# Macaron block (FFN, sparse attention, FFN) on eight cores: order of the first loads, warming matmuls and a new order table

## The chip, the cores and the metric

The kernel runs on the 8 cores of one Trainium2 chip. Each core computes one of the 8 sequences of the batch; the cores don't exchange anything. The time is that of the device in microseconds (us), of the slowest core. Lower is better.

## The reference, cut to what matters

```python
def ffn(x, W_r, W_k, W_v, mu_r, mu_k):            # x: 1024 tokens x 256 channels, per sequence
    x_prev = shift_by_one_token(x)
    xr = mu_r * x + (1 - mu_r) * x_prev
    xk = mu_k * x + (1 - mu_k) * x_prev
    r = sigmoid(xr @ W_r.T)
    return r * (square(relu(xk @ W_k.T)) @ W_v.T)

def attn(x, ...):                                  # 16 heads of 16 channels
    q, k, v = split(x @ qkv_w.T + qkv_b)
    # a query looks at 40 offsets only: 0..32 and 48, 64, 96, 128, 192, 256, 384 tokens back
    logit[o] = (q . k[n - o]) / 4 * (1 + q . scale_embed[o]) + pos_bias[o]
    p = softmax over the 40 offsets
    out = sum_o p[o] * v[n - o] * if_gain
    return out * sigmoid(x @ gate_w.T + gate_b) @ out_w.T + out_b

x = x + 0.5 * ffn(layernorm(x))
x = x + attn(layernorm(x))
x = x + 0.5 * ffn(layernorm(x))
```

All of it is float32. The same FFN weights serve both FFNs.

## The kernel before, in words

A sequence is cut into 8 tiles of 128 tokens (t = 0 to 7). Each tile goes through three stages: the first FFN (names begin with `f0_`), the attention, and the second FFN (`f1_`). Every stage is cut into parts, and each part is a function that puts its instructions on one engine. A part of the FFN is, in the order of its data: `stats` (DVE, L408 to L412: mean and variance), `nrm` (POOL, L572 and L574: reciprocal deviation and shift), `norm` (ACT, L654), `T` (PE, L798: two transposes of the tile into `psX`), `xT` (ACT, L666: four activations that write `other`, the part of the previous token), `mix` (DVE, L439: four operations that write `xk` and `xr`), `kr` (PE: 8 matmul instructions of the k projection, L820, and 4 of the r projection, L823), `act` (ACT, L675 to L680: relu, tanh, square), `v` (PE, L834: the third projection) and `end` (DVE, L448 and L451).

In the attention, `a_T` transposes, `qk` (L840) and `vg` (L861) project q, k, v and the gate; `V` (DVE, L469) writes the values of a tile. `scores` (PE, L883 to L889) computes the 33 near offsets for all heads; ACT copies them out (`ssb`), SP stores them to DRAM (`sstore`, L376) and loads them back turned into token order (`near`, four DMAs, L385), and `mult` (DVE, L486) takes them up. The next tile's `scores` writes the same part of PSUM and waits for that `mult`. `vstore` (SP, L339) stores the values of a tile to DRAM, `vload` (SP, L352 and L355) loads them back moved by 48, 64 and 96 tokens. The probabilities take a similar way through DRAM (`pstore` on ACT's queue, `pload` on SP's), and `pv` (PE, L944) and `out` (PE, L963) end the attention.

What each engine does in which order is set by the table `PLACES`: one number for each part and tile. Every engine sorts its parts by their numbers and goes through them in that order, with semaphores between the engines. An engine never takes a later part while an earlier one waits. SP sorts `vstore`, `vload`, `pload`, `sstore`, `near` and the final stores in the same way.

Two things stand outside the table. The loads at the start are issued by SP in the order of the code: x of tile 0, `first` (a unit matrix and the mixing factors), W_k and W_r together (512 KB), x of tile 1 (128 KB), W_v, x of tiles 2 and 3, x of tiles 4 to 7, then the attention's weights. And the PE has warming matmuls, which multiply zeros and whose result nobody reads (`warm_up`, L974; each is two matmul instructions in the trace): 9 of them at the start, 6 behind `f0_T` of tile 0 and 6 behind `f0_T` of tile 1.

`psX` holds one transposed tile. A `T` or `a_T` therefore waits until the transposed tile before it has been read: `f0_T` of tile 1 waits for `f0_mix` of tile 0 (`wait_x_free`).

## Time and profile before

| | |
|---|---|
| median of 3 runs | 188.53 us (187.25 to 190.74) |
| the profiled execution | 181.61 us |
| its span, slowest core (core 2) | 179.8 us |
| spans of the 8 cores | 175.6 to 179.8 us |
| busy: PE | 153.9 us (86%) |
| busy: DVE | 131.4 us (73%) |
| busy: POOL | 108.5 us (60%) |
| busy: ACT | 100.1 us (56%) |
| the chain that ended last | PE 50%, DMA 15%, DVE 14%, ACT 8%, issue 7% |

The span goes from the first to the last instruction on a core. The profiled execution is 1.8 us longer than the span of its slowest core, and 6.9 us shorter than the median of the runs. All rows below are of core 2 unless they say otherwise. Times in a timeline are us from the start of the span.

### The profile page before, as it was taken

To read this page: it belongs to the slowest core of one execution; us is meant where nothing else is said; L and a number is where in the kernel's file an instruction comes from. 1 tells how busy PE (TensorE), PEld (TensorE's weight loads), DVE (VectorE), ACT (ScalarE), POOL (GpSimd) and SP (SyncE) were. 2 spreads that over 40 slices of the span, in tenths; PEclk is the share of its full clock that TensorE was granted. 3 is DMA by queue.
4 is the path that set the end of the run, shared out by engine and by line. 5 is a ranking of instruction groups with operands and counts; after the bars stand their busy time and mean duration, and the time that the engine had idled before them with its cause. 6 is when DMAs were issued, how large, how long until landed. Compare 5 with 4: busy or idle time off the path is not lost.

```text
span 179.8 us, 4558 instructions; the slowest of 8 cores (175.6 to 179.8 us)
## 1 busy us (share of the span) xinstructions
PE 153.9 (86%) x1658; PEld 117.3 (65%) x1658; DVE 131.4 (73%) x294; ACT 100.1 (56%) x281; POOL 108.5 (60%) x116
## 2 busy tenths in 40 slices
PE   7849896999999768999598899999759499899992
PEld 7739774997878636667376658647427465669771
DVE  6074596833785798898799965999995599597443
ACT  2322967699764589438249346746571252164940
POOL 7142059598929939935999987599967003631100
PEclk9999999999999996999999999999988999999999
DMA  5998220002424947692976778647969557421011
GB/s 111 155 374 311 106 108 14 0 0 103 143 86 165 172 42 233 165 156 72 185 241 176 88 217 171 60 168 176 210 132 121 142 165 109 120 84 33 0 58 58
DMA packets 46237, 23.51 MB, mean 131 GB/s; under 512 B 35944, under 2 KB 41672, under 8 KB 46088
## 3 DMA queue, kind: packets, MB, share of 16 engines
q1 hardware_dynamic: 12296, 21.07, 40.5%
q10 hardware_dynamic: 33920, 2.16, 14.1%
q8 instruction: 13, 0.21, 0.5%
q14 instruction: 8, 0.07, 0.1%
HBM read 13.49 MB, written 9.73 MB: 129 GB/s over the span
## 4 chain that ended last, share of the span: by engine, by line
PE 50%; DMA 15%; DVE 14%; ACT 8%; issue 7%; SPq 2%; POOL 1%; ACTq 0%; DVEq 0%; POOLq 0%
DMA scores<-ssb 7%; PE psQ L840 6%; PE psK L834 5%; PE psK L820 5%; PE psV L944 5%; PE psK L823 4%; DMA lg<-scores 4%; DMA X<-x 4%; PE psV L861 3%; PE psF L914 3%; PE psV L840 3%; PE psX L798 3%; PE psS L902 2%; PE psQ L963 2%; PE psS L889 2%
## 5 line engine op out<-in xcount | busy, mean ns | idle before, releaser
L597 POOL TENSOR_TENSOR prod<-kT,qT 128x512 f32<-128x512 f32 (+1 forms) x24 | 37.8, 1605 | 11.6 <-ACT qT L702 4.7
L610 POOL TENSOR_TENSOR fpv<-Vm,ex 128x512 f32<-128x512 f32 x16 | 18.9, 1200 | 16.3 <-DVE ftok L539 16.3
L572 POOL TENSOR_TENSOR f_rstd<-f_mv,mhalf 128x1 f32<-128x1 f32 x16 | 11.1, 697 | 25.5 <-DVE f_mv L412 25.5
L666 ACT ACTIVATE other<-psX,nmu 128x128 f32<-128x128 f32 x64 | 18.3, 373 | 5.6 <-PE psX L798 5.5
L719 ACT ACTIVATE kbd<-kT,few_sb 128x256 f32<-128x256 f32 x32 | 18.7, 769 | 0.2
L820 PE MATMUL psK<-xk,w 128*128 128x128 f32 x128 | 18.1, 287 | 0.0
L654 ACT ACTIVATE f_xn<-X,f_shift,f_rstd 128x256 f32<-128x256 f32 x16 | 9.7, 605 | 14.9 <-POOL f_shift L574 14.9
L439 DVE SCALAR_TENSOR_TENSOR xk<-psX,first_sb,other 128x128 f32<-128x128 f32 x32 | 9.7, 344 | 11.0 <-ACT other L666 10.9
L944 PE MATMUL psV<-pk,vp 128*32 128x128 f32 x256 | 17.5, 399 | 0.0
L834 PE MATMUL psK<-w,ka 128*128 128x256 f32 x64 | 16.6, 384 | 1.0 <-ACT ka L680 1.0
L820 PEld LDWEIGHTS psK<-xk,w 128*128 128x128 f32 x128 | 16.6, 200 | 1.0 <-issue 0.7
L823 PE MATMUL psK<-w,xr 128*128 128x256 f32 x64 | 16.6, 382 | 0.0
L840 PE MATMUL psQ<-a_xT,w 128*128 128x128 f32 x128 | 16.0, 278 | 0.6 <-DVE X L553 0.6
L840 PEld LDWEIGHTS psQ<-a_xT,w 128*128 128x128 f32 x128 | 14.9, 192 | 1.5 <-issue 1.4
L610 POOL TENSOR_TENSOR fpv<-V,ex 128x768 f32<-128x768 f32 x8 | 13.7, 1715 | 0.0
L834 PEld LDWEIGHTS psK<-w,ka 128*128 128x128 f32 x64 | 11.4, 190 | 3.5 <-ACT th L677 2.1
L675 ACT ACTIVATE kr<-psK 128x256 f32<-128x256 f32 x16 | 6.4, 398 | 12.8 <-PE psK L823 12.8
L798 PE MATMUL psX<-first_sb,f_xn 128*128 128x128 f32 x32 | 6.9, 299 | 6.9 <-ACT f_xn L654 5.8
L749 ACT ACTIVATE ssb<-psS 128x512 f32<-128x512 f32 x16 | 8.7, 599 | 7.1 <-PE psS L889 7.0
L486 DVE SCALAR_TENSOR_TENSOR lg<-psS,lg 128x320 f32<-128x320 f32 x16 | 7.1, 484 | 6.8 <-DMA lg<-scores 5.4
L823 PEld LDWEIGHTS psK<-w,xr 128*128 128x128 f32 x64 | 11.2, 195 | 0.8
L770 ACT ACTIVATE ex<-ex 128x640 f32<-128x640 f32 x8 | 6.0, 746 | 10.2 <-DVE ex L510 10.2
(85 smaller groups left out, 364.0 us busy)
## 6 DMA issues: line engine op xcount, KB each, us to landing
scores<-ssb SPq DMA_DIRECT2D x8, 512.0 KB, 2.9
...
lg<-scores SPq DMA_DIRECT2D x32, 66.0 KB, 2.2
...
probabilities<-pk SPq DMA_DIRECT2D x2, 512.0 KB
...
```

The lines of the kernel that those rows point to most:

```text
L439: last = nc.vector.scalar_tensor_tensor(dst[:, f, t % 2, ch, :], psX[:, 0, ch * P:(ch + 1) * P], mu[:, ch:ch + 1], other[:, i, ch, t * P:( ...
L572: nc.gpsimd.tensor_tensor(rstd, mv[:, 1:2], mhalf[:, :], ALU.pow).then_inc(S[who + "_rstd"], 1)
L597: last = nc.gpsimd.tensor_tensor(prod[:, :, k:k + n, :], keys, qT[:, t % 2, :, :].unsqueeze(2) .to_broadcast([P, DC, n, P]), ALU.mult)
L610: last = nc.gpsimd.tensor_tensor(fpv[:, k:k + n, :].rearrange("p o (h d) -> p o h d", d=HD), src.rearrange("p o (h d) -> p o h d", d=HD), ...
L666: last = nc.scalar.activation(other[:, i, ch, 1 + t * P:1 + (t + 1) * P], psX[:, 0, ch * P:(ch + 1) * P], ACT.Copy, scale=nmu[:, i, ch:ch ...
L719: last = nc.scalar.activation(kbd[:, t % 2, :, :, h], kT[:, :, PAD + t * P:PAD + (t + 1) * P], ACT.Copy, scale=mask4[:, h:h + 1])
L798: last = nc.tensor.transpose(psX[:, 0, ch * P:(ch + 1) * P], x[:, ch * P:(ch + 1) * P], ident)
L820: nc.tensor.matmul(psK[:, t % 2, 0, e * P:(e + 1) * P], wk[:, ch, e * P:(e + 1) * P], xk[:, f, par, ch, :], start=(ch == 0), stop=(ch == D ...
L823: last = nc.tensor.matmul(psK[:, t % 2, 1, :], xr[:, f, par, ch, :], wr[:, ch, :], start=(ch == 0), stop=(ch == DC - 1))
L834: last = nc.tensor.matmul(psK[:, t % 2, 0, :], ka[:, f, t % 2, ch, :], wv[:, ch, :], start=(ch == 0), stop=(ch == DC - 1))
L840: last = nc.tensor.matmul(dst, w4[:, ch, col:col + P], a_xT[:, t % 2, ch, :], start=(ch == 0), stop=(ch == DC - 1))
L944: nc.tensor.matmul(psV[rows_out, ch, :], vp[:, t % 3, g, a, :], pk[:, t % 2, :, 2 * g + a], start=False, stop=False, skip_group_check=True)
```

## The change

It has four parts.

1. x of tile 1 is loaded in front of the FFN weights.
2. W_k and W_r come as two loads of 256 KB with a semaphore each; `kr` of tile 0 waits for W_k ahead of its k matmuls and for W_r ahead of its r matmuls.
3. The warming matmuls are 11 at the start (9 before), 7 behind `f0_T` of tile 0 (6 before) and 2 behind `f0_T` of tile 1 (6 before).
4. All numbers of `PLACES` are new, and with them the order on every engine.

```diff
 PLACES = {
...
-    "f0_T": (1.342, 4.755, 11.399, 18.441, 21.926, 26.126, 33.215, 36.084),
+    "f0_T": (-9.327, -6.351, 15.066, 18.998, 22.317, 26.160, 32.574, 36.869),
...
             load_x(0)
             sp.dma_start(first[:, :], c["first"]).then_inc(S["first_loaded"], 16)
-            sp.dma_start(w3[:, 0:2, :, :], c["w_ffn"][:, 0:2, :, :]).then_inc(S["wkr_loaded"], 16)
             load_x(1)
+            sp.dma_start(w3[:, 0, :, :], c["w_ffn"][:, 0, :, :]).then_inc(S["wk_loaded"], 16)
+            sp.dma_start(w3[:, 1, :, :], c["w_ffn"][:, 1, :, :]).then_inc(S["wr_loaded"], 16)
             sp.dma_start(w3[:, 2, :, :], c["w_ffn"][:, 2, :, :]).then_inc(S["wv_loaded"], 16)
...
                 if t == 0:
-                    pe.wait_ge(S["wkr_loaded"], 16)
+                    pe.wait_ge(S["wk_loaded"], 16)
...
+                if t == 0:
+                    pe.wait_ge(S["wr_loaded"], 16)
                 for ch in range(DC):
                     last = nc.tensor.matmul(psK[:, t % 2, 1, :], xr[:, f, par, ch, :], wr[:, ch, :],
...
             pe.wait_ge(S["still_zero"], 1)
-            warm_up(9)
+            warm_up(11)
...
                 if part == "f0_T" and t < 2:
-                    warm_up(6)
+                    warm_up(7 if t == 0 else 2)
```

The PE's order at the start of the program, before. L974 are the warming matmuls, L798 the transposes `T`, L820 and L823 the two halves of `kr`, L834 is `v`.

```order
L974 MATMUL psF<-still 128x128 x9
L798 MATMUL psX<-first_sb,f_xn 128x128 x2
L974 MATMUL psF<-still 128x128 x6
L798 MATMUL psX<-first_sb,f_xn 128x128 x2
L974 MATMUL psF<-still 128x128 x6
L820 MATMUL psK<-xk,w 128x128 x4
L823 MATMUL psK<-w,xr 128x256 x2
L798 MATMUL psX<-first_sb,f_xn 128x128 x2
L820 MATMUL psK<-xk,w 128x128 x4
L823 MATMUL psK<-w,xr 128x256 x2
L834 MATMUL psK<-w,ka 128x256 x2
```

The same place now (the lines have moved: L977 warming, L799 `T`, L821 and L826 `kr`, L837 `v`).

```order
L977 MATMUL psF<-still 128x128 x11
L799 MATMUL psX<-first_sb,f_xn 128x128 x2
L977 MATMUL psF<-still 128x128 x7
L799 MATMUL psX<-first_sb,f_xn 128x128 x2
L977 MATMUL psF<-still 128x128 x2
L821 MATMUL psK<-xk,w 128x128 x4
L826 MATMUL psK<-w,xr 128x256 x2
L837 MATMUL psK<-w,ka 128x256 x2
L821 MATMUL psK<-xk,w 128x128 x4
L826 MATMUL psK<-w,xr 128x256 x2
L799 MATMUL psX<-first_sb,f_xn 128x128 x4
```

`v` of tile 0 now stands ahead of `kr` of tile 1, and the transpose of tile 2 behind it. From there up to `qk` of tile 0 the PE has the same parts in both orders.

SP's order in the attention, before: from the store of tile 2's scores up to that of tile 3. L376 is `sstore`, L352 and L355 `vload`, L385 `near`, L366 and L368 `pload`, L339 `vstore`.

```order
L376 DMA scores<-ssb 128x1024
L352 DMA Vm<-values 128x2x256
L355 DMA Vm<-values 128x256
L385 DMA lg<-scores 32x528 x4
L366 DMA pk<-probabilities 32x1024 x3
L366 DMA pk<-probabilities 32x512
L368 DMA pk_before<-probabilities 32x512
L339 DMA values<-V 128x256
L376 DMA scores<-ssb 128x1024
```

The same stretch now (`sstore` L377, `vstore` L340, `vload` L353 and L356, `near` L386, `pload` L367 and L369).

```order
L377 DMA scores<-ssb 128x1024
L340 DMA values<-V 128x256
L353 DMA Vm<-values 128x2x256
L356 DMA Vm<-values 128x256
L386 DMA lg<-scores 32x528 x4
L367 DMA pk<-probabilities 32x1024 x3
L367 DMA pk<-probabilities 32x512
L369 DMA pk_before<-probabilities 32x512
L377 DMA scores<-ssb 128x1024
```

`vstore` of tile 3, which waits for `V` of tile 3 on DVE, has moved from behind `near` of tile 2 to in front of it. In the same way `vload` of tiles 1 and 3 now stands ahead of `near` of the same tile. On DVE, `V` of tile 3 has moved from behind `sum` and `a_stats` of the softmax of tile 1 to right behind `ftok` of tile 0.

## Rows read from the trace of the kernel before

**Rows 1.** Spans and mean granted clock of three of the cores.

```profile
core 1: 179.5 us, clock 0.981
core 2: 179.8 us, clock 0.981
...
core 4: 176.1 us, clock 0.990
```

**Rows 2.** Stretches (start:end, length), busy us, granted clock, DMA share, GB/s.

```profile
0.00:12.00 12.00, 7.46 (x33) 6.90 (x33) 5.45 (x21) 3.62 (x7) 4.98 (x11) 1.00 0.76 188
...
30.00:60.00 30.00, 30.00 (x301) 25.50 (x301) 18.51 (x44) 21.27 (x63) 23.76 (x26) 1.00 0.26 82
60.00:90.00 30.00, 23.84 (x318) 16.35 (x316) 25.29 (x40) 19.86 (x52) 22.07 (x19) 0.94 0.76 147
90.00:120.00 30.00, 27.89 (x400) 20.07 (x404) 25.93 (x45) 17.75 (x50) 25.81 (x21) 1.00 0.70 165
120.00:150.00 30.00, 24.01 (x299) 16.51 (x292) 25.33 (x46) 15.37 (x46) 16.68 (x15) 0.94 0.79 153
```

**Rows 3.** Timeline, first 31 us: start, us, instructions [idle before, released by].

```profile
1.63 0.42 SPq L318 DMA_DIRECT2D w<-w_ffn  x1
...
6.08 0.66 PE L798 MATMUL psX<-first_sb,f_xn 128*128 128x128 f32 x2 [0.83 <-ACT f_xn L654]
...
6.78 1.14 ACT L666 ACTIVATE other<-psX,nmu 128x128 f32<-128x128 f32 x4 [0.84 <-PE psX L798]
...
9.44 0.43 DVE L408 BATCH_NORM_STATS2 f_st<-X 128x6 f32<-128x256 f32 x1 [5.07 <-DMA X<-x]
...
10.74 0.60 DVE L439 SCALAR_TENSOR_TENSOR xr<-psX,first_sb,other 128x128 f32<-128x128 f32 x2
...
11.97 0.69 PE L798 MATMUL psX<-first_sb,f_xn 128*128 128x128 f32 x2 [2.67 <-ACT f_xn L654]
...
12.45 2.77 PE L974 MATMUL psF<-still 128*128 128x128 f32 x12
...
15.01 1.92 PE L820 MATMUL psK<-xk,w 128*128 128x128 f32 x8
...
17.97 1.06 PE L820 MATMUL psK<-xk,w 128*128 128x128 f32 x8
...
18.50 0.42 ACT L680 ACTIVATE ka<-kr 128x256 f32<-128x256 f32 x1
...
19.73 1.03 PE L834 MATMUL psK<-w,ka 128*128 128x256 f32 x4
...
30.13 1.06 PE L840 MATMUL psQ<-a_xT,w 128*128 128x128 f32 x8
```

**Rows 4.** Timelines of other cores: first core 1, then core 4 twice.

```profile
10.17 0.43 DVE L408 BATCH_NORM_STATS2 f_st<-X 128x6 f32<-128x256 f32 x1 [5.83 <-DMA X<-x]
...
7.66 0.43 DVE L408 BATCH_NORM_STATS2 f_st<-X 128x6 f32<-128x256 f32 x1 [3.18 <-DMA X<-x]
...
13.22 1.26 PE L820 MATMUL psK<-xk,w 128*128 128x128 f32 x8
```

**Rows 5.** DMA issues: count, KB each, us from issue to landing.

```profile
lg<-scores SPq DMA_DIRECT2D x32, 66.0 KB, 2.2
...
w<-w_ffn SPq DMA_DIRECT2D x1, 512.0 KB, 5.3
...
first_sb<-first SPq DMA_DIRECT2D x1, 66.0 KB, 2.7
```

**Rows 6.** Timeline around `near` of tile 2 (SP) and DVE's parts beside it.

```profile
69.37 1.71 SPq L385 DMA_DIRECT2D lg<-scores  x4
...
68.14 1.38 DVE L539 TENSOR_TENSOR ftok<-fpv 128x256 f32<-128x256 f32 x1
...
72.29 0.42 DVE L469 TENSOR_TENSOR V<-psV,few_sb 128x256 f32<-128x256 f32 x1 [0.87 <-PE psV L840]
...
73.91 0.89 DVE L486 SCALAR_TENSOR_TENSOR lg<-psS,lg 128x320 f32<-128x320 f32 x2 [0.17 <-PE psS L902]
```

More of the change, by code:

```diff
@@ new lines @@
+    "mask": (30.019, 36.103, 41.286),
+    "k": (30.159, 39.868, 47.205, 60.317, 74.205, 86.022, 99.676, 109.306),
+    "V": (30.327, 42.400, 57.243, 60.610, 80.177, 94.207, 111.080, 120.390),
+    "kbd": (30.907, 44.434, 54.925, 63.260, 78.517, 88.522, 100.865, 109.488),
+    "near": (32.088, 50.592, 62.124, 73.318, 88.151, 99.166, 111.105, 124.144),
+    "scores": (33.119, 46.666, 57.822, 72.800, 79.297, 93.437, 106.378, 120.338),
+    "gate": (34.770, 44.632, 57.880, 69.078, 79.964, 91.767, 112.015, 121.705),
@@ new lines @@
+    "vstore": (35.748, 36.941, 53.545, 61.751, 85.944, 99.574, 113.452, 127.973),
+    "prod": (35.784, 40.233, 48.725, 64.893, 71.357, 90.884, 100.037, 111.954),
+    "ob": (36.001, 42.825, 45.562, 48.714, 64.036, 105.377, 127.995, 168.117),
+    "far": (36.195, 44.565, 63.171, 71.763, 81.139, 93.453, 106.613, 123.633),
+    "ssb": (38.032, 45.464, 57.891, 72.357, 79.088, 93.873, 108.946, 117.395),
+    "vp": (41.462, 76.454, 80.427, 101.479, 108.283, 123.689, 144.955, 145.518),
+    "fsb": (43.837, 48.083, 67.337, 73.163, 80.609, 98.523, 112.365, 122.924),
@@ new lines @@
+    "flg": (43.870, 49.476, 70.527, 78.237, 89.381, 105.208, 113.102, 131.058),
+    "farT": (43.938, 48.842, 64.101, 73.848, 89.042, 103.003, 109.639, 124.035),
+    "mult": (44.150, 54.237, 66.704, 79.605, 91.477, 102.689, 115.368, 130.857),
+    "qs": (44.178, 49.881, 66.491, 72.970, 82.405, 99.111, 109.600, 128.772),
+    "bias": (44.677, 55.986, 67.602, 79.841, 92.531, 105.273, 119.282, 131.052),
+    "mx": (45.124, 56.080, 67.774, 84.220, 95.782, 108.769, 121.013, 133.778),
+    "vload": (45.720, 48.040, 61.847, 72.836, 97.432, 104.542, 115.103, 137.925),
@@ new lines @@
+    "sub": (47.565, 59.505, 72.380, 86.110, 95.830, 111.417, 122.834, 134.383),
+    "exp": (47.911, 58.539, 72.548, 84.289, 99.031, 114.566, 123.328, 133.171),
+    "sum": (49.672, 61.973, 73.802, 89.062, 97.905, 116.841, 124.613, 134.871),
+    "rcp": (49.734, 65.382, 75.914, 89.686, 98.364, 118.723, 127.421, 135.021),
+    "pstore": (52.021, 68.475, 78.989, 90.416, 107.040, 116.417, 131.782, 140.102),
+    "p": (52.471, 65.417, 77.100, 91.007, 98.455, 118.986, 127.470, 136.530),
+    "fpv": (52.903, 67.103, 72.088, 92.493, 107.124, 116.524, 136.981, 143.813),
@@ L147 @@
+    "ftok": (60.561, 73.705, 88.116, 103.423, 112.334, 127.994, 138.093, 143.124),
+    "pload": (70.013, 78.310, 90.402, 103.778, 113.563, 125.801, 145.872, 153.498),
[3 rows of a table added]
+    "out": (78.756, 90.296, 99.865, 121.142, 132.695, 140.117, 147.424, 155.800),
+    "x_att": (82.470, 92.540, 99.714, 121.409, 136.686, 139.886, 150.814, 153.323),
[10 rows of a table added]
 }
```

50 lines of the change are left out of this document (8 added, 42 removed), and 48 rows, old and new, of the table PLACES.

## The prediction

> **What bounds the kernel now.** I read the spans of the cores first, then busy time by stretch, then the timeline of the start, and last the timeline around SP's queue in the attention.
>
> The spans differ by core: 176.1 us on core 4, 179.5 and 179.8 us on cores 1 and 2, with nearly the same clock [rows 1]. The work is the same on all. What differs is when x of tile 1 arrives: DVE takes it up at 7.66 us on core 4, and at 10.17 and 9.44 us on cores 1 and 2 [rows 3, 4]. So tile 1 comes 2.1 us later on these two (9.8 against 7.7), and they end 3.5 us later. A delay in the first 10 us is thus not absorbed on the way; it arrives at the end in full or more.
>
> The stretches say why. In the first 12 us the PE is busy for 7.46 us, mostly with warming matmuls. From 30 to 60 us it is busy all 30.00 us: whoever reaches this stretch earlier leaves it earlier. From 60 to 150 us it is busy for 75.7 of 90 us (23.84 + 27.89 + 24.01), with DVE at 25 to 26 of 30 in each third, so there the engines hand over to one another and no engine is full [rows 2].
>
> The timeline of the start shows the chain on core 2. ACT has written `other` of tile 0 at 7.92 (6.78 + 1.14), so `mix` of tile 0 could begin. But DVE has the statistics of tile 1 in front of it and sits idle for 5.07 us until the DMA of x lands, at 9.44. `mix` ends at 11.34, the transpose of tile 1 starts at 11.97, 12 warming instructions follow at 12.45, and only then, at 15.01, the first real matmuls: 1.92 us for 8 of them, where the next 8 of the same kind take 1.06 (17.97). `qk` of tile 0 starts at 30.13 [rows 3].
>
> **The change part by part.** *Load order.* x of tile 1 moves into the place where the 512 KB load was issued, at 1.63. Its landing isn't in the trace; the bounds are the 2.7 us of the 66 KB load issued just ahead, and the 5.3 us of the 512 KB load issued at this very place [rows 3, 5]. That gives 4.3 to 6.9; I take 4.7, nearer to the small load since 128 KB is twice 66. DVE then has the statistics behind it when `other` of tile 0 is done. From statistics to transpose the way is 2.53 us (9.44 to 11.97) [rows 3], so a landing up to 6.6 costs nothing, and one at 6.9 costs 0.3.
>
> `mix` of tile 0 starts at 7.92 and takes some 1.1 us (two pairs of operations, of which the second is the row of 0.60 us). It ends at about 9.1 instead of 11.34. The transpose of tile 1, which waits for it, starts at 9.1.
>
> *Warming matmuls.* The 4 extra instructions at the start take 0.9 us (12 took 2.77, start to start about 0.214), against 0.83 us of idle PE in front of the first transpose [rows 3]: nothing. The ones behind tile 0's transpose fill a wait: 14 x 0.214 = 3.0 us from about 6.6 is 9.6 at the lower clock, half of that at the higher, against 9.1. So 0 to 0.5. Behind tile 1's transpose 4 instructions stand instead of 12: 0.48 us for the transpose (11.97 to 12.45) and 0.86 instead of 2.56. The first real matmul comes at about 10.5 to 10.9 at the lower clock, 9.8 at the higher; before it was 15.01.
>
> *Two weight loads.* In the old order 706 KB (x, `first`, both weights) had landed at 6.93 on core 2, and 834 KB at 9.44 [rows 3, 5]. In the new one W_k is complete after 578 KB and W_r after 834 KB, so at the latest at 6.9 and 9.4 plus the 0.42 of one more issue. They are needed at about 10.5 and, behind the k matmuls, at 11.4 or later. Nothing waits; without this cover the price would be their lateness, one for one. All later loads are issued 0.42 later; x of tiles 2 and 3 has the same bytes ahead as before and is needed only for the transpose of tile 2, at about 17.
>
> *Order up to `qk` of tile 0.* `v` of tile 0 now stands ahead of `kr` of tile 1, so the PE waits for ACT in between. From the first real matmul to the end of ACT's square it took 3.91 us (15.01 to 18.92) [rows 3]. `v` can start at 10.6 + 3.9 = 14.5, and `kr` of tile 1 some 0.9 later (1.03 with the tail that overlaps), 15.4, against 17.97. The lead has shrunk to 2.6 us here. From there to `qk` the PE has the same parts but one, which took 12.2 us before (17.97 to 30.13). It is now paced by `psX`: transpose, four activations (1.14), `mix` (1.1) and hops of 0.3 make 2.75 us a tile; two such rounds behind `kr` of tile 1 (1.76, from 17.97 to the start of the next part at 19.73), then `kr` of tile 3, `v` of tile 2 and the attention's first transpose with its copy (1.76, 0.9 and some 0.6) are 10.5 us. `qk` comes at 25.9 to 26.0: 4.1 us earlier. Had the first matmuls run at the higher clock (0.86 us less by the two rows of 8, and 0.4 for their r half, and 0.7 at the warming), it would be 6 us. The bounds are 2.6 us (the old 12.2 us again) and 6.
>
> The Trainium skill, page "TensorE: Matmul & The Clock Gate", section "What's actually happening", says that the moment at which the clock rises varies from run to run, and that the ramp is worth under 1% of a typical span and shouldn't be fitted to. By it the sum should stay at the lower clock's 4.1 and give 184.4. This trace has both levels in its first two `kr`, 1.92 and 1.06 us.
>
> *From there on.* The PE is full from 30 to 60 us, so the lead is carried. A check from the other side: core 4 starts its first real matmul at 13.22 [rows 4] and ends at 176.1. All cores would now start at about 10.6, since x no longer decides; core 4 would end at 176.1 - 2.6 = 173.5, and a core that is a little slower from the same start at 174 to 175. Between 175.7 (179.8 - 4.1) and 173.5 I take 174.9, a gain of 4.9 us.
>
> *The rest of the table.* From 60 us on parts change places by one to three on PE, up to ten on ACT. I cost this at nothing, with bounds: the gain is at most the 14.3 us that the PE is idle from 60 to 150, and the loss is the SP rival below.
>
> **Sum.** 179.8 - 4.9 = 174.9 us of span, 176.7 for the profiled execution (181.61). The median of the runs is 188.53; I take the same 4.9 off: 183.6 us, 2.6% less.
>
> **The rivals.** *The lead is carried, the rest is neutral* (183.6; 181.5 to 185.8). For it: the three cores and the full PE from 30 to 60.
>
> *The middle gains too.* The new order puts `v` of tiles 1 to 3 of the second FFN ahead of `pv`, and `near` of tile 0 ahead of `vstore`. If a fifth of the 14.3 us idle goes, 3 us more: 180.6. Against it: DVE is at 25 of 30 us there already, so gaps can't close by much.
>
> *Part of it is given back.* The lead meets waits that don't move with it: the DMA's round trips in a stretch where its share is 0.70 to 0.79 [rows 2]. If 1 to 4 us are lost: about 186.
>
> *Slower than before: SP's queue.* `vstore` of tile 3 now stands ahead of `near` of tile 2, and waits for `V` of tile 3. Before, `near` was issued at 69.37 and `V` ended at 72.71 [rows 6]. If `V` keeps its time, the four loads wait for it, for the store's issue and two of `vload` (1.3): they go out at 74.0, land some 4 us later (1.7 to issue, 2.2 to land [rows 5]), and `mult`, which started at 73.91, starts at 78: 4.1 us later, with `scores` of tile 3 behind it. `vload` ahead of `near` at tiles 1 and 3 costs 0.9 each. That is 5.9 against a lead of 4.9: 189.5. It decides from the point where `V` of tile 3 comes more than 4 us behind the landing of the stored scores. Against it: `V` has moved up on DVE to right behind `ftok`, which ended at 69.52, so it would end at 69.9 and `mult` be late by 1.3.
>
> **How the numbers follow.** The chances are 0.50 for the lead alone, 0.17 for a gain in the middle, 0.22 for part given back, 0.11 for SP's queue. About 2% is what a measurement of this kernel can tell from no change; 2% off is 184.8. Of the first 0.37 lies below that and 0.13 within; the second is all faster; the third is all within; of the fourth 0.08 lies above +2% (if it recurs at more tiles) and 0.03 within. So 0.54 faster, 0.38 same, 0.08 slower. The range is 179.5 to 188.0: it holds the first three cases, and leaves out the fourth and the far end of the second. The likeliest case's own is 181.5 to 185.8.
>
> **What would show it.** Right: on every core DVE's statistics of tile 1 lie before 7 us without idle time of several us in front; the first L821 at 10 to 11 us; `qk` of tile 0 at 25 to 27.5; the PE full in the 30 us behind it; spans of the cores within 2 us of one another. Wrong: a wait of `kr` for its weights, a start of L821 after 12, `mult` idle for `lg<-scores` at tile 2, or PE idle time between 60 and 150 us well above 14.3 us. The prediction fails if the lead at `qk` is there and the end isn't earlier, or if the first matmuls still wait for a load.

## The result and the profile after

| | before | after |
|---|---|---|
| median of the runs | 185.94 us (20 runs) | 186.28 us (20 runs) |
| ratio after / before | | 1.0141, 95% interval 1.0096 to 1.0186 |
| profiled execution | 181.61 us | 185.04 us |
| spans of the 8 cores | 175.6 to 179.8 us | 178.6 to 183.2 us |
| busy: PE, DVE | 153.9, 131.4 us | 154.2, 133.9 us |
| chain: PE, DMA | 50%, 15% | 59%, 7% |

The ratio is formed from undisturbed executions alone (12 of the 20 here, 2 to 6 of an experiment's kernel), while the medians, and the columns of equal clock further down, are over all executions, so they can differ. The changed kernel is 1.4% slower. That is within the 2% of "no change", but on the other side than forecast: 183.6 us had been said against 188.53, a ratio of 0.974.

Spans and granted clock of cores 0, 1, 2 and 4 after, to set beside [rows 1]:

```profile
core 0: 179.8 us, clock 0.981
core 1: 182.1 us, clock 0.972
core 2: 182.6 us, clock 0.972
...
core 4: 183.2 us, clock 0.951
```

The granted clock differs by core, and the cores with the lower clock are by and large the longer ones (178.6 and 179.8 us at 0.981, 183.2 at 0.951). So cores are compared below at the same clock. That is a comparison and not a cause: a PE that waits more may also be granted less, and a loss of that kind it would not show.

The stretches of core 2 after, with the columns of [rows 2]:

```profile
0.00:12.00 12.00, 9.29 (x56) 8.51 (x56) 6.41 (x24) 5.15 (x13) 6.96 (x13) 1.00 0.77 198
30.00:60.00 30.00, 27.41 (x277) 22.82 (x276) 18.52 (x41) 20.95 (x61) 23.94 (x24) 1.00 0.29 90
60.00:90.00 30.00, 24.50 (x330) 17.32 (x328) 25.91 (x40) 18.36 (x50) 23.54 (x19) 0.94 0.81 149
90.00:120.00 30.00, 24.78 (x343) 17.62 (x340) 23.20 (x43) 18.83 (x51) 21.68 (x18) 1.00 0.79 161
120.00:150.00 30.00, 24.47 (x329) 16.43 (x330) 24.93 (x43) 11.74 (x35) 16.29 (x16) 0.94 0.59 128
```

The PE does more in the first 12 us (9.29 against 7.46). From 30 to 60 us it is no longer full: 27.41 against 30.00. From 60 to 150 us it is idle for 16.2 us (90 less 73.75) against 14.3.

The idle time between 30 and 60 us is a single wait. Core 2's first wait of the PE behind 30 us, after and then before:

```profile
53.72 0.44 PE L925 MATMUL psF<-first_sb,fsb 128*128 128x128 f32 x2 [2.59 <-ACT fsb L757]
```

```profile
61.71 0.44 PE L798 MATMUL psX<-first_sb,a_xn 128*128 128x128 f32 x2 [1.14 <-ACT a_xn L686]
```

After, all eight cores have the same 27.41 us of PE work from 30 to 60 us, whether they came early or late. Before, the wait of 1.14 us lies just outside that stretch on core 2; on cores 0, 3, 4 and 6, whose `qk` of tile 0 came at 27.6 to 28.4 us, it lies inside, and they have 28.86.

The start on core 2 after, from its timeline, beside [rows 3]:

```profile
4.74 0.43 DVE L409 BATCH_NORM_STATS2 f_st<-X 128x6 f32<-128x256 f32 x1 [0.49 <-DMA X<-x]
...
9.54 1.06 PE L821 MATMUL psK<-xk,w 128*128 128x128 f32 x8
10.44 1.03 PE L826 MATMUL psK<-w,xr 128*128 128x256 f32 x4
...
13.54 1.05 PE L821 MATMUL psK<-xk,w 128*128 128x128 f32 x8
...
18.16 0.41 PE L799 MATMUL psX<-first_sb,f_xn 128*128 128x128 f32 x2 [2.48 <-DVE xr L440]
...
19.68 1.91 PE L821 MATMUL psK<-xk,w 128*128 128x128 f32 x8
...
27.17 0.41 PE L799 MATMUL psX<-first_sb,f_xn 128*128 128x128 f32 x2 [0.56 <-ACT a_xT L695]
27.41 0.83 PE L843 MATMUL psQ<-a_xT,w 128*128 128x128 f32 x6
```

The head does what the change says: statistics of tile 1 at 4.74 us (before 9.44), first real matmul at 9.54 (before 15.01) and at the higher clock. That is a lead of 5.5 us. At `qk` of tile 0 it is 2.7 us (27.41 against 30.13), on core 0 1.7 (26.1 against 27.8), on core 4 0.5 (27.1 against 27.6), by the medians of the eight cores 1.5 (27.2 against 28.7).

**A loop in the middle.** `mult` of a tile frees PSUM for the next tile's `scores`; ACT copies them out (`ssb`), SP stores 512 KB, loads them back with four transfers, and the next `mult` can start. Nothing in that chain runs ahead. From the timelines of core 0 before (SP's, PE's, ACT's and DVE's rows put together), tile 2 to tile 3:

```profile
71.00 0.89 DVE L486 SCALAR_TENSOR_TENSOR lg<-psS,lg 128x320 f32<-128x320 f32 x2 [0.22 <-DMA lg<-scores]
...
72.03 0.31 PE L883 MATMUL psS<-kbd,qT 64*32 64x128 f32 x2 [0.82 <-DVE lg L486]
...
73.33 1.09 ACT L749 ACTIVATE ssb<-psS 128x512 f32<-128x512 f32 x2 [1.15 <-PE psS L889]
...
74.44 0.34 SPq L376 DMA_DIRECT2D scores<-ssb  x1
...
78.86 1.87 SPq L385 DMA_DIRECT2D lg<-scores  x4
...
82.35 0.90 DVE L486 SCALAR_TENSOR_TENSOR lg<-psS,lg 128x320 f32<-128x320 f32 x2 [0.45 <-ACT lg L763]
```

The same round on core 0 after:

```profile
71.28 2.34 PE L843 MATMUL psQ<-a_xT,w 128*128 128x128 f32 x16
71.40 0.89 DVE L487 SCALAR_TENSOR_TENSOR lg<-psS,lg 128x320 f32<-128x320 f32 x2 [2.29 <-PE psS L905]
...
73.55 1.07 PE L917 MATMUL psF<-prod,late_sb 128*32 128x256 f32 x16
74.55 0.31 PE L886 MATMUL psS<-kbd,qT 64*32 64x128 f32 x2
...
75.87 1.09 ACT L750 ACTIVATE ssb<-psS 128x512 f32<-128x512 f32 x2 [3.59 <-PE psS L892]
...
76.98 0.34 SPq L377 DMA_DIRECT2D scores<-ssb  x1
...
80.57 1.76 SPq L386 DMA_DIRECT2D lg<-scores  x4
...
84.86 0.91 DVE L487 SCALAR_TENSOR_TENSOR lg<-psS,lg 128x320 f32<-128x320 f32 x2 [0.84 <-DMA lg<-scores]
```

Before, `scores` of tile 3 begins 1.03 us behind `mult` of tile 2. After, `qk` of tile 4 (2.34 us) and `far` of tile 3 (1.07) run ahead of it, and it begins 3.15 us behind. SP and DVE then run as late: the round takes 13.46 us instead of 11.35. Only `qk` has changed places with `scores` (69.171 and 72.800 in the new table, 74.794 and 70.072 in the old). `far` stands ahead of `scores` in both orders, but before it had been run by the time of `mult`, as `qk` did not yet stand in front of it. The two rows on core 0 before:

```profile
70.15 1.07 PE L914 MATMUL psF<-prod,late_sb 128*32 128x256 f32 x16
...
76.58 2.05 PE L840 MATMUL psQ<-a_xT,w 128*128 128x128 f32 x16
```

Such legs, start to start, summed over the seven rounds from tile 0 to tile 7 (each leg the median over the eight cores of the profiled execution), in us. The last column is the cost in time at equal clock, the mean of the three columns of the table in the next section.

| kernel | mult to scores | scores to store | store to loads | loads to mult | sum | cost |
|---|---|---|---|---|---|---|
| before | 12.5 | 18.0 | 27.0 | 33.5 | 91.0 | 0 |
| after | 14.6 | 18.9 | 25.8 | 34.0 | 93.3 | +2.4 |
| `new_order_old_head` | 14.5 | 18.9 | 27.1 | 34.0 | 94.5 | +6.3 |
| `new_fix_tile7` | 12.0 | 20.3 | 27.3 | 35.2 | 94.8 | +2.1 |
| `new_fix_both` | 12.3 | 20.0 | 30.3 | 35.1 | 97.7 | +1.3 |
| `new_order_near_first` | 16.6 | 18.3 | 27.2 | 33.8 | 96.0 | +3.0 |
| `tile1_first_again` | 12.1 | 18.0 | 28.5 | 34.7 | 93.4 | -1.5 |
| `before_short_loop` | 11.3 | 17.1 | 26.7 | 34.2 | 89.3 | -2.1 |
| `before_short_loop_2` | 11.2 | 17.4 | 27.5 | 35.8 | 92.0 | -1.1 |
| `tile1_first_short_loop_2` | 11.3 | 17.1 | 26.6 | 37.3 | 92.2 | -2.0 |
| `new_order_short_loop` | 9.7 | 19.2 | 29.6 | 34.6 | 93.1 | +0.4 |

Two thirds of the loop are the two legs that hold the transfers, with the waits in them (60.5 of 91.0 before). The new table lengthens the legs of PE and ACT by 2.9 us (33.4 against 30.5).

The sum is nothing but the time from `mult` of tile 0 to that of tile 7. It grows too when only the first of them comes earlier, and it is of one execution with its own clock. So it doesn't rank the kernels (97.7 costs 1.3 us, 94.5 costs 6.3), and it doesn't show that the loop sets the time. The legs of PE and ACT alone follow the cost better: 28.4 to 28.9 us cost -2.1 to +0.4, 30.2 to 30.5 cost -1.5 to 0, and 32.3 to 34.9 cost +1.3 and more. The experiments have to decide.

Behind the loop there is a second loss. From `mult` of tile 7 to the end it takes 38.5 us before and 40.5 after (medians of the cores). Ahead of the loop nothing is lost: `mult` of tile 0 starts 19.4 us behind `qk` of tile 0 on every core before and 19.6 on every core after.

### The profile page after: what moved, and what is told of

It reads as the page before. It is cut to its first block, busy times and chain, and to the rows that moved or that the text cites. A ratio compares the mean times of both kernels' runs of the same rounds, so it can differ in the third digit from the quotient of the medians.

```text
span 183.2 us, 4555 instructions; the slowest of 8 cores (178.6 to 183.2 us)
## 1 busy us (share of the span) xinstructions
PE 154.2 (84%) x1656; PEld 117.7 (64%) x1656; DVE 133.9 (73%) x294; ACT 99.7 (54%) x281; POOL 107.1 (58%) x116
## 3 DMA queue, kind: packets, MB, share of 16 engines
q10 hardware_dynamic: 33920, 2.16, 14.2%
## 4 chain that ended last, share of the span: by engine, by line
PE 59%; DVE 12%; ACT 11%; issue 7%; DMA 7%; SPq 1%; POOL 1%; ACTq 0%; POOLq 0%; DVEq 0%
PE psQ L843 8%; PE psV L947 8%; PE psK L837 7%; PE psK L821 7%; PE psK L826 6%; DMA X<-x 3%; PE psV L953 3%; PE psF L917 3%; PE psX L799 3%; PE psS L892 3%; PE psS L905 2%; DVE lg L497 2%; DMA scores<-ssb 2%; ACT kbd L720 2%; ACT ssb L750 2%
## 5 line engine op out<-in xcount | busy, mean ns | idle before, releaser
L598 POOL TENSOR_TENSOR prod<-kT,qT 128x512 f32<-128x512 f32 (+1 forms) x24 | 36.3, 1542 | 16.3 <-ACT kT L708 6.8
L611 POOL TENSOR_TENSOR fpv<-Vm,ex 128x512 f32<-128x512 f32 x16 | 18.7, 1192 | 18.9 <-DVE ftok L540 16.0
L573 POOL TENSOR_TENSOR f_rstd<-f_mv,mhalf 128x1 f32<-128x1 f32 x16 | 9.5, 596 | 26.0 <-DVE f_mv L413 26.0
L837 PE MATMUL psK<-w,ka 128*128 128x256 f32 x64 | 18.0, 406 | 5.5 <-ACT ka L681 5.4
L667 ACT ACTIVATE other<-psX,nmu 128x128 f32<-128x128 f32 x64 | 18.3, 376 | 7.8 <-PE psX L799 7.7
L843 PE MATMUL psQ<-a_xT,w 128*128 128x128 f32 x128 | 17.8, 298 | 1.9 <-DVE X L554 1.9
L843 PEld LDWEIGHTS psQ<-a_xT,w 128*128 128x128 f32 x128 | 16.7, 210 | 3.1 <-issue 3.1
L821 PE MATMUL psK<-xk,w 128*128 128x128 f32 x128 | 18.0, 286 | 0.0
L821 PEld LDWEIGHTS psK<-xk,w 128*128 128x128 f32 x128 | 17.0, 200 | 1.0 <-issue 0.4
L837 PEld LDWEIGHTS psK<-w,ka 128*128 128x128 f32 x64 | 11.6, 198 | 9.1 <-ACT th L678 5.8
L826 PE MATMUL psK<-w,xr 128*128 128x256 f32 x64 | 16.8, 385 | 0.0
L799 PE MATMUL psX<-first_sb,f_xn 128*128 128x128 f32 x32 | 6.6, 288 | 9.2 <-ACT f_xn L655 5.1
L826 PEld LDWEIGHTS psK<-w,xr 128*128 128x128 f32 x64 | 11.3, 197 | 0.9
L449 DVE SCALAR_TENSOR_TENSOR rv<-th,psK 128x256 f32<-128x256 f32 x16 | 6.7, 419 | 6.8 <-PE psK L837 6.6
L518 DVE TENSOR_REDUCE sm<-ex 128x16 f32<-128x640 f32 x8 | 10.0, 1249 | 2.3 <-ACT ex L771 2.3
L799 PEld LDWEIGHTS psX<-first_sb,f_xn 128*128 128x128 f32 x32 | 3.5, 140 | 12.6 <-ACT f_xn L655 9.6
```

Source lines behind the costliest of these rows:

```text
L518: nc.vector.tensor_reduce(sm[:, :], ex[:, t % 2, :, :].rearrange("p o h -> p h o"), AX.X, ALU.add)\
L598: last = nc.gpsimd.tensor_tensor(prod[:, :, k:k + n, :], keys, qT[:, t % 2, :, :].unsqueeze(2) .to_broadcast([P, DC, n, P]), ALU.mult)
L611: last = nc.gpsimd.tensor_tensor(fpv[:, k:k + n, :].rearrange("p o (h d) -> p o h d", d=HD), src.rearrange("p o (h d) -> p o h d", d=HD), ...
L667: last = nc.scalar.activation(other[:, i, ch, 1 + t * P:1 + (t + 1) * P], psX[:, 0, ch * P:(ch + 1) * P], ACT.Copy, scale=nmu[:, i, ch:ch ...
L799: last = nc.tensor.transpose(psX[:, 0, ch * P:(ch + 1) * P], x[:, ch * P:(ch + 1) * P], ident)
L821: nc.tensor.matmul(psK[:, t % 2, 0, e * P:(e + 1) * P], wk[:, ch, e * P:(e + 1) * P], xk[:, f, par, ch, :], start=(ch == 0), stop=(ch == D ...
```

## The experiments

The 16 kernels below ran in five batches, each on one chip and each with the kernel before beside it. A number of the table `PLACES` is written as part[tile] in the diffs. The last three columns give, for core executions at a granted clock of 0.976 to 0.984, 0.966 to 0.976 and 0.955 to 0.966, the median span less that of the kernel before in the same batch. The kernel before itself had 177.5 to 177.9, 177.7 to 178.4 and 180.4 to 180.6 us there in all five batches. A column can rest on as few as 2 core executions, most rest on 5 to 20. Differences of half a microsecond in them mean little. The row "after" is taken against batch 1. "None" stands where there was too little for a ratio.

| kernel (batch) | median, us | before | ratio (95%) | 0.98 | 0.97 | 0.96 |
|---|---|---|---|---|---|---|
| after | 186.28 | 185.94 | 1.0141 (1.0096 to 1.0186) | +1.7 | +3.1 | +2.4 |
| `old_order_new_head` (1) | 196.83 | 188.83 | 1.0229 (1.0080 to 1.0379) | 0.0 | +0.5 | +0.2 |
| `new_order_old_head` (1) | 191.35 | 188.83 | 1.0311 (1.0202 to 1.0420) | +5.1 | +7.0 | +6.7 |
| `new_fix_tile3` (1) | 192.32 | 188.83 | 1.0228 (1.0098 to 1.0358) | +3.6 | +3.3 | +1.6 |
| `new_fix_tile7` (1) | 187.03 | 188.83 | 1.0080 (1.0017 to 1.0143) | +2.3 | +2.7 | +1.3 |
| `old_order_tile1_first` (2) | 193.58 | 188.40 | none | -0.7 | -0.5 | +0.7 |
| `new_fix_tile3b` (2) | 197.88 | 188.40 | 1.0130 (1.0027 to 1.0233) | +2.3 | +2.9 | +2.0 |
| `new_fix_both` (2) | 189.45 | 188.40 | 1.0116 (1.0002 to 1.0230) | +0.8 | +1.8 | +1.4 |
| `new_order_near_first` (2) | 191.14 | 188.40 | none | +2.0 | +4.1 | +3.1 |
| `tile1_first_again` (3) | 187.23 | 183.79 | 1.0034 (0.9948 to 1.0121) | -2.0 | -1.0 | -1.6 |
| `tile1_first_pstore_late` (3) | 183.86 | 183.79 | 1.0006 (0.9920 to 1.0092) | -1.1 | -0.7 | -2.5 |
| `before_pstore_late` (3) | 185.64 | 183.79 | 0.9983 (0.9880 to 1.0087) | +1.1 | -0.4 | -1.4 |
| `new_order_short_loop` (4) | 193.06 | 189.61 | none | +0.5 | +2.0 | -1.3 |
| `before_short_loop` (4) | 186.40 | 189.61 | none | -2.2 | -1.8 | -2.4 |
| `tile1_first_short_loop` (4) | 186.37 | 189.61 | none | -3.5 | -1.1 | -2.5 |
| `before_short_loop_2` (5) | 184.03 | 186.03 | 0.9893 (0.9783 to 1.0002) | -1.9 | -0.4 | -1.0 |
| `tile1_first_short_loop_2` (5) | 183.24 | 186.03 | 0.9852 (0.9764 to 0.9941) | -3.4 | -0.6 | -2.1 |

**The two halves of the change apart.** One kernel takes the loads and warming matmuls with the old table, the other the new table alone.

```diff
 # old_order_new_head: the changed kernel, but
-PLACES = (the table of after)
+PLACES = (the table of before)
 # new_order_old_head: the kernel before, but
-PLACES = (the table of before)
+PLACES = (the table of after)
```

> The old order table with the new loads, split weights and warming matmuls. Theory A (the new table loses what the head gains): the lead at qk of tile 0 reaches the end, 1.5 to 3 us faster than the kernel before (ratio 0.984 to 0.992). Theory B (a lead of the head is absorbed by waits on DMA and DVE in any order): ratio 1.00, within 0.5%.

> The new order table with the old loads and warming matmuls. Theory A: the table's own loss without the head's gain, slower than the changed kernel: ratio to the kernel before 1.025 to 1.04. Theory B: the head is worth nothing, so the same as the changed kernel, 1.01 to 1.02.

The new table alone costs 5.1 to 7.0 us at equal clock. So the table is the loss. Part of this cost is at the start, and the changed kernel does not have that part: with the old loads and the new table `qk` of tile 0 came at 30.4 us (median of the cores; 28.7 before, 27.2 after). The new loads alone gain nothing with the old table, and 3.4 to 4.3 us with the new one (after against `new_order_old_head`). In that pair the lead at `qk` was 3.2 us by one trace of each, so as far as these show it reached the end in full. With the old table the ratio even says 2.3% slower (1.0080 to 1.0379), from two executions at a low clock; at equal clock it is 0.0 to 0.5 us, and whether the order itself lowered the clock was not tested. Why nothing is gained: the timeline of core 3 of `old_order_new_head`:

```profile
11.22 1.92 PE L821 MATMUL psK<-xk,w 128*128 128x128 f32 x8
...
11.52 0.43 DVE L409 BATCH_NORM_STATS2 f_st<-X 128x6 f32<-128x256 f32 x1 [1.72 <-DMA X<-x]
...
14.08 0.43 DVE L409 BATCH_NORM_STATS2 f_st<-X 128x6 f32<-128x256 f32 x1 [0.97 <-ACT f_xn L655]
...
15.04 0.61 DVE L440 SCALAR_TENSOR_TENSOR xk<-psX,first_sb,other 128x128 f32<-128x128 f32 x2
...
16.31 0.41 PE L799 MATMUL psX<-first_sb,f_xn 128*128 128x128 f32 x2 [1.59 <-DVE xr L440]
16.55 1.06 PE L821 MATMUL psK<-xk,w 128*128 128x128 f32 x8
```

The first matmul is early (11.22), but `mix` of tile 1 (15.04) stands on DVE behind statistics that wait for x of tile 2 (11.52), so the second `kr` comes at 16.55 and `qk` at 28.5 (28.5 to 31.1 on the eight cores), where the kernel before had 27.6 to 30.5. The load was moved, the order behind it had been made for its old place.

**Tile 1 first in the old table.**

```diff
 # old_order_tile1_first, and again as tile1_first_again: old_order_new_head, but
-f0_xT[1] 11.751   f0_act[0] 13.113   f0_mix[1] 15.432   f0_kr[1] 16.160
+f0_xT[1] 10.900   f0_act[0] 11.000   f0_mix[1]  8.600   f0_kr[1] 11.300
```

> The old order table and the new head, with four numbers of the table changed: on ACT xT of tile 1 and act of tile 0 ahead of norm of tile 2, on DVE mix of tile 1 ahead of the statistics of tiles 2 to 4, on PE kr of tile 1 ahead of the transpose of tile 2. Theory A2 (in the old table the chain of tile 1 stands behind parts that wait for x of tiles 2 and 3, which lands near 11.5 us; the new loads only pay once tile 1 is taken first): kr of tile 1 starts at about 12.5 instead of 16.6, qk of tile 0 at 25 to 26.5 instead of 28.5, and the end is 1.5 to 3 us earlier than in the old table with the new head. Theory B (a lead of the head is absorbed in any order): qk earlier but the end within 0.5 us, ratio 1.00.

> The old table with the new head, in which tile 1's `xT`, `mix` and `kr` stand ahead of tile 2's parts, a second time, beside the two kernels below on one chip. Theory (the lead of the head is eaten by the transfers of the attention: on all cores of its first run `mult` of tile 3 waited for the loads of the stored scores, 3.2 to 5.3 us against 0.6 to 2.9 on seven cores of the kernel before): `qk` of tile 0 at 26 to 27, at least 1 us ahead of the kernel before, but `mult` of tile 3 no earlier than 83, and the time within 1% of the kernel before. Rival (the lead was there at the end too and was hidden by the clock in that run): the time is 1 to 2% below the kernel before.

`qk` of tile 0 came at 26.3 to 28.1 us in the first run and 25.8 to 28.3 in the second, against 27.6 to 30.5: a lead of 1.6 and 2.5 us by the medians. These leads are rough: the four profiled kernels with the old head and the old table have medians from 27.4 to 29.6 us. The time was not less by the ratio: 1.0034, interval across 1. At equal clock the cores gained 1 to 2 us in the second run and 0.2 in the first, and 1.4 in `tile1_first_pstore_late` below (means of the three columns). So part of the lead arrives, and how much is not settled. What is lost goes at `mult` of tile 3, which waits for a transfer. Two cores of `tile1_first_again`, DVE's timeline:

```profile
83.20 0.90 DVE L487 SCALAR_TENSOR_TENSOR lg<-psS,lg 128x320 f32<-128x320 f32 x2 [3.27 <-DMA lg<-scores]
...
86.45 0.90 DVE L487 SCALAR_TENSOR_TENSOR lg<-psS,lg 128x320 f32<-128x320 f32 x2 [6.68 <-DMA lg<-scores]
```

On all eight cores it waits 1.2 to 6.7 us for the loads of the stored scores; before, the wait was 2.9 us at most.

**Two places of the new table.** `new_fix_tile3` and `new_fix_tile3b` give tile 3's round less to stand behind, `new_fix_tile7` tile 7's, `new_fix_both` joins the last two.

```diff
 # new_fix_tile3
-kbd[3] 63.260   qk[4] 69.171   qs[3] 72.970
+kbd[3] 67.400   qk[4] 73.700   qs[3] 76.000
 # new_fix_tile3b
-kbd[3] 63.260   qk[4] 69.171   far[2] 63.171
+kbd[3] 67.400   qk[4] 73.300   far[2] 57.700
 # new_fix_tile7
-vg[6] 108.475   qs[6] 109.600   f1_T[1] 114.305
+vg[6] 100.600   qs[6] 108.600   f1_T[1] 121.200
 # new_fix_both: those of tile3b and of tile7
```

> The changed kernel with three numbers of the table changed: kbd of tile 3 on ACT behind fsb of tile 2, qk of tile 4 on PE behind pv of tile 0, qs of tile 3 behind farT of tile 3. Theory A (the scores chain is held up on PE between tiles 2 and 3): scores of tile 3 starts 3 to 4 us earlier relative to scores of tile 2 (10.5 instead of 14.2), and the end comes 2 to 4 us earlier than in the changed kernel: ratio to the kernel before 0.99 to 1.005. Rival C (the loss lies in SP's queue or in DMA time, not on PE): no change, ratio 1.01 to 1.02.

> The changed kernel with three other numbers changed: vg of tile 6 ahead of the second FFN's first transpose, qs of tile 6 ahead of pv of tile 3, the second FFN's transpose of tile 1 behind out of tile 3. Theory A: scores of tile 7 starts 3 to 4 us earlier relative to scores of tile 6 (11 instead of 15.1), and the end 2 to 4 us earlier: ratio to the kernel before 0.99 to 1.005. Rival C: no change, ratio 1.01 to 1.02.

> The changed kernel with three numbers changed: kbd of tile 3 behind fsb of tile 2 on ACT; on PE far of tile 2 ahead of scores of tile 2 and qk of tile 4 behind scores and qs of tile 3; qs of tile 3 keeps its place. Theory A: scores of tile 3 starts 10.5 to 11.5 us behind scores of tile 2 (14.2 in the changed kernel) and scores of tile 4 about 11.5 behind that, so the end is 2 to 3 us earlier than in the changed kernel at the same clock. Rival E (DVE sets the pace from tile 3 on, so what PE wins between tiles 2 and 3 is lost by tile 4): scores of tile 4 within 0.7 us of the changed kernel's, and the same end.

> The changed kernel with the three numbers at tile 3 and the three at tile 7 together. Theory A: the two losses add up, so the end is 4 to 6 us earlier than in the changed kernel at the same clock, ratio to the kernel before 0.97 to 0.99. Rival E: no more than the repair at tile 7 alone gives, ratio 1.00 to 1.01.

Tile 7's edit did what it should: on cores 1 and 5 `scores` of tile 7 followed that of tile 6 after 12.5 and 12.8 us instead of 15.1 on core 0 after, and the ratio is 1.0080 where it was 1.0141 (the intervals overlap; at equal clock 2.1 us instead of 2.4). Tile 3's edit moved the loss: on core 6 `scores` of tile 3 came 12.0 us behind that of tile 2 (14.2 on core 0 after), and that of tile 4 14.2 us behind tile 3's (11.4). `new_fix_tile3b`, which also took `far` of tile 2 out of the way, had 12.1 and 12.5 us there (core 6) and cost as much as the changed kernel, +2.4 by the mean of its columns. The PE's timeline of core 6 of `new_fix_tile3` shows the next wait in the round:

```profile
70.88 1.59 PE L917 MATMUL psF<-prod,late_sb 128*32 128x256 f32 x16 [2.87 <-POOL prod L598]
...
72.40 0.43 PE L886 MATMUL psS<-kbd,qT 64*32 64x128 f32 x2
```

With both edits the leg from `mult` to `scores` is back at 12.3 us, but that from `scores` to the store grew from 18.9 to 20.0, the transfers' two legs from 59.8 to 65.4 us, and the ratio is 1.0116, hardly better. Mending two places recovers about 1 us of the 2.4, where 4 to 6 had been expected.

**SP's order.** The forecast's rival: `near` ahead of the stores and loads of the values, as before the change.

```diff
 # new_order_near_first
-vstore[3] 61.751   vload[1] 48.040   vload[3] 72.836
+vstore[3] 62.300   vload[1] 50.700   vload[3] 73.400
```

> The changed kernel with three numbers of SP's order changed: vstore of tile 3 behind near of tile 2, vload of tiles 1 and 3 behind near of the same tile. Rival C (SP's queue holds up mult): mult of tile 2 up to 4 us earlier and the end 2 to 4 us earlier than in the changed kernel. Theory A (mult of tile 2 waits for PE's qs, not for near): mult of tile 2 within 0.3 us of the changed kernel's, same end, ratio 1.01 to 1.02.

No gain: +2.0 to +4.1 us against the kernel before, where the changed kernel has +1.7 to +3.1. `mult` of tile 2 still waited for PE (core 7: 71.18, 2.09 us for the `qs` matmuls). It did so on all eight cores, and on six of the eight in the changed kernel. These columns rest on 2, 8 and 9 core executions, enough to say that SP's order is not the 2 to 4 us of gain that the rival expected.

**The store that runs beside.** In the old order ACT issues the store of tile 1's probabilities (264 KB) some 2 to 3 us ahead of the store of tile 3's scores. These kernels issue it behind the exponent of tile 2.

```diff
 # tile1_first_pstore_late and before_pstore_late
-pstore[1] 74.844
+pstore[1] 77.300
```

> As `tile1_first_again`, but ACT issues the store of the probabilities of tile 1 (264 KB) behind the exponent of tile 2 instead of ahead of `ssb` of tile 3, about 5 us later, so that it no longer runs beside the store of the scores of tile 3. Theory (the core's own two stores share the DMA engines): the store of the scores of tile 3 lands after 3 to 3.8 us instead of 5.2 to 6.0, its loads are issued at 77 to 78, `mult` of tile 3 starts 1 to 1.5 us earlier, at about 82 (then it waits for `flg`), and the time is about 1 us less than that of `tile1_first_again`. Rival (the memory that the eight cores share sets the landing, or the four loads themselves do): that store still takes 5 us or more and `mult` of tile 3 doesn't move; the time is the same.

> The kernel before with the one change that the store of the probabilities of tile 1 is issued behind the exponent of tile 2. Theory (own stores collide): the store of the scores of tile 3 lands 1 to 2 us sooner, the wait of `mult` of tile 3 for its loads (1.4 to 2.9 us on most cores) is nearly gone, and the time falls by 0.5 to 1.5 us (to 0.993 to 0.997 of the kernel before). Rival: that wait stays, and the time is the same.

DMA issues around tile 3's scores, KB and us from issue to landing: first the kernel before, core 3, then `before_pstore_late`, core 1.

```profile
scores<-ssb SPq DMA_DIRECT2D x1, 512.0 KB, 5.3
```

```profile
scores<-ssb SPq DMA_DIRECT2D x1, 512.0 KB, 2.6
```

Over the eight cores: 4.4 to 5.7 us before and 2.6 to 3.4 with the one number changed; 4.5 to 6.2 in `tile1_first_again` and 2.9 to 5.0 with it. That the two stores collide is shown. The time did not follow (0.9983 and 1.0006, both across 1): the loads behind the store now run beside the moved store, and `mult` of tile 3 still waited up to 2.8 us for them in `before_pstore_late`. Its rival, that the wait stays and the time is the same, was right.

**A shorter loop.** The loop theory says that what stands between `mult` and the store counts one for one. So `scores` and `ssb` go ahead of whatever isn't needed for them.

```diff
 # before_short_loop (twice); tile1_first_short_loop (twice) has the same on tile1_first
-scores[2] 65.133   scores[6] 109.732   ssb[6] 109.696   ssb[7] 124.128   pstore[5] 121.967
+scores[2] 59.700   scores[6] 108.500   ssb[6] 109.300   ssb[7] 121.900   pstore[5] 124.600
 # new_order_short_loop: the changed kernel with vg[6], qs[6], f1_T[1] and kbd[3] as above, and
-scores[1] 46.666   far[3] 71.763   scores[3] 72.800   scores[7] 120.338   ssb[2] 57.891   ssb[5] 93.873
+scores[1] 45.600   far[3] 69.000   scores[3] 69.100   scores[7] 119.600   ssb[2] 57.870   ssb[5] 91.500
```

> The changed kernel with ten places altered so that less stands between `mult` of a tile and the store of the next tile's scores: `scores` of tiles 1, 3 and 7 ahead of a `kr`, a `qk` and a `vg`, `ssb` of tiles 2 and 5 ahead of `gate`, `kbd` of tile 3 behind `fsb`, and tile 7's three places of `new_fix_tile7`. Theory (the loop from `mult` over the stored scores to the next `mult` sets the time between 45 and 140 us): the legs from `mult` to the store fall from 14.5 + 18.9 us over seven rounds to about 28, `mult` of tile 7 comes 3 to 5 us earlier on a core of the same clock, and the time is 2 to 4 us below that of the changed kernel, or at 0.99 to 1.0 of the kernel before. Rival (the engines' total work sets it, and parts that are moved back cost what the loop gains): the legs shrink, but the time stays at 1.01 to 1.02 of the kernel before.

> The kernel before with five places altered: `scores` of tile 2 ahead of `far`, `scores` of tile 6 with its `ssb` ahead of `qk` and `q` of tile 7, `ssb` of tile 7 ahead of the store of the probabilities of tile 5. Theory (the loop sets the time): the leg from `mult` to `scores` falls from 2.7 to about 1.1 us at tile 2 and from 2.6 to 1.1 at tile 6, that from `scores` of tile 7 to its store from 3.35 to 2.5; 3.9 us less in the loop, of which the transfers may take back half: 2 to 4 us less time, 0.98 to 0.99 of the kernel before. Rival (engines' work or the transfers alone): the legs shrink and the legs of the transfers grow by as much; the time is the same within 0.5%.

> The same five places in the old table with the new head, tile 1 first. Theory (the loop sets the time, and a lead is kept if the loop behind it is no longer): `qk` of tile 0 at 26 to 27, 2 us ahead of the kernel before, the same shorter legs, and 3 to 5 us less time than the kernel before (0.975 to 0.985). Rival: the transfers land when they did, and the time is within 0.5% of the kernel before.

> The same kernel as `tile1_first_short_loop` again, beside `before_short_loop_2`. Theory (the loop sets the time): a ratio to the kernel before of 0.975 to 0.99 with an interval below 1, and cores 2 us faster than those of the kernel before at the same granted clock. Rival (the last call's difference was its chip): a ratio within 0.5% of 1.

> The same kernel as `before_short_loop` again. Theory (the loop sets the time): a ratio to the kernel before of 0.985 to 0.99; the kernel with the new head beside it is up to 1 us faster still, if the lead of the head is kept at all. Rival: a ratio within 0.5% of 1.

On the old table with the new head the ratio is 0.9852 with the interval below 1, on the old table alone 0.9893 with the interval just reaching 1. The medians were 2.8 and 2.0 us below the kernel before in this batch and 3.2 below in the one before it, and all twelve columns of these four kernels are below 0. So the version with the new head is faster than the kernel before, and than the changed kernel, which was slower than it. On the new table the same idea takes the loss at equal clock from about 2.4 to about 0.4 us, with columns from -1.3 to +2.0.

PE around `scores` of tile 2 (first two rows) and tile 6 (the rest), core 4 of `tile1_first_short_loop_2`:

```profile
60.62 0.31 PE L886 MATMUL psS<-kbd,qT 64*32 64x128 f32 x2 [0.88 <-ACT kbd L720]
...
61.83 1.07 PE L917 MATMUL psF<-prod,late_sb 128*32 128x256 f32 x16
...
109.01 0.38 PE L799 MATMUL psX<-first_sb,f_xn 128*128 128x128 f32 x2
109.61 0.31 PE L886 MATMUL psS<-kbd,qT 64*32 64x128 f32 x2 [0.22 <-ACT kbd L720]
...
110.80 1.38 PE L843 MATMUL psQ<-a_xT,w 128*128 128x128 f32 x10
```

`far` and `qk` now stand behind `scores`. At tile 6 the leg from `mult` fell from 2.5 to 1.05 us (median of the cores). At tile 2 it stayed at 2.6: there `scores` waits for ACT's `kbd`, whose place I had left as it was. At tile 7 `scores` was stored 2.4 us behind its start instead of 3.4. Two of three places worked, and the legs of PE and ACT are 2.1 us shorter in sum, where 3.9 had been expected. The legs of the transfers were longer in that profiled execution, so the sum of the loop did not fall in it (92.2 against 91.0; in `before_short_loop` it did, 89.3); the gain in time is measured, its place in the loop is not fully shown. One rival was not taken apart: the five numbers also move the store of tile 5's probabilities behind that of tile 7's scores. The store of tile 7's scores landed after 6.2 to 7.7 us before and 5.4 to 7.5 in `before_short_loop_2`, so little of the gain can be a shorter landing.

## Why the prediction was wrong

**Load order: right in kind, the landing was mis-sized on some cores.** "That gives 4.3 to 6.9; I take 4.7". DVE took tile 1 up at 4.2 to 5.0 us on four cores and at 6.53 on core 3, but at 7.64, 7.80 and 7.90 on cores 4, 1 and 7, with 2.7 to 3.6 us of idle time. That a landing up to 6.6 costs nothing was right: core 3 started its first real matmul at 9.76, among the early ones. On the other three x still decides, and "all cores would now start at about 10.6" was a spread from 9.5 to 11.7.

**Warming and the two loads: right.** `mix` ended at 8.7 (said 9.1), the first matmul came at 9.54 on core 2 (said 9.8 at the higher clock), seven of the eight cores had it at the higher clock (core 7 took 1.91 us for its 8), and neither L821 nor L826 waited for a load.

**Order up to `qk`: mis-sized.** "`qk` comes at 25.9 to 26.0: 4.1 us earlier" was 27.41, 2.7 earlier. On core 2 the lower bound of 2.6 just held; by the medians of the cores the lead was 1.5. The second `kr` was even better than said (13.54 against 15.4), but from there to `qk` 13.9 us passed where 10.5 were costed. Between the transposes of tiles 2 and 3 are 2.86 us as costed; then the third `kr` fell back to the lower clock (1.91 us at 19.68), the transpose of tile 4 came 4.5 us behind that of tile 3 instead of 2.75, and `qk` 4.7 behind that one instead of 3.3. The Trainium skill, page "TensorE: Matmul & The Clock Gate", section "What's actually happening", says that the moment of the rise varies and isn't to be fitted to. By it the lead would have stayed at 4.1 us. This trace shows less, since the clock also fell again behind the start.

**"The PE is full from 30 to 60 us, so the lead is carried": right up to `mult` of tile 0, and the reason was wrong.** The full PE was a matter of where the stretch was cut: core 2's wait of 1.14 us lies at 60.57 to 61.71, and four other cores had it inside. Nor did the lead open the 2.59 us of idle time after: core 7, which led by 0.1 us, has them as core 2 does, so they come from the new order. Behind `mult` of tile 0 the PE does not decide alone, and what becomes of a lead depends on the table. With the new table a lead of 3.2 us brought 3.4 to 4.3. With the old one, leads of 1.6 us (`old_order_tile1_first`) and 2.5 us (`tile1_first_again`) brought 0.2 and 1.5 us at equal clock, and nothing that the time of the slowest core shows. With the shorter loop the new head adds 0.2 and 0.9 us to what the loop alone gains in the two batches (means of the three columns).

The check of that step was a false friend. Core 2 before ended 3.7 us behind core 4 with `qk` of tile 0 only 2.6 us later (30.1 against 27.6), and I read that as "arrives at the end in full or more". 1.1 us more passed on core 2 than on core 4 between `mult` of tile 0 and of tile 7, and `mult` of tile 3 waited there for the transfer. DVE's timeline of core 2 before (core 0 has no such wait in the row at 82.35 above, and neither has core 4):

```profile
86.66 0.90 DVE L486 SCALAR_TENSOR_TENSOR lg<-psS,lg 128x320 f32<-128x320 f32 x2 [1.97 <-DMA lg<-scores]
```

**"The rest of the table. I cost this at nothing": the step that turned the sign.** The new table alone cost 5.1 to 7.0 us, and the 3.4 to 4.3 that the head gains with it leave +1.7 to +3.1. In the changed kernel the part behind `qk` comes to about 4 us, an estimate: the 2.4 us of cost at equal clock and the 1.5 us of lead that did not show. It lies in the loop, where the legs of PE and ACT grew by 2.9 us, and behind it, where the way from `mult` of tile 7 to the end grew by 2.0. I had gone by how many places parts moved and by the engines' busy time, and not by the chain from tile to tile. One of its places could have been priced ahead: the table puts `qk` of tile 4 in front of `far` and `scores` of tile 3, which are 2.34 + 1.07 us, by rows of before 2.05 + 1.07.

**The rivals.** "Part of it is given back", through "the DMA's round trips", named a place where part of a lead is lost in the old order (`mult` of tile 3) and priced it at 1 to 4 us; the new table's loss is of another kind and larger. SP's queue had the right sign and the wrong mechanism: `near` of tile 2 was not late (66.97 on core 0, where `mult` waited for PE's `qs` 2.29 us; on core 2 alone the transfer came last). The kernel moved the other way although the lead at `qk` was there, which is the case in which, it was said, "the prediction fails".

What stays open: why `mult` of tile 7 to the end takes 2.0 us longer after, which is as much as the loop lost and stands in the trace of every kernel with the new table (medians of 39.2 to 40.7 us; 38.5 to 39.1 with the old). `new_fix_tile7` has 39.2 there, but no experiment was made for it. Open too is why the transfers' legs grow when the others shrink, beyond the one collision that was shown.
